# One rounding in place of two, and work moved between engines, in a post-norm transformer layer

## The chip, the cores and the metric

The kernel runs on one core of one Trainium2 chip. The metric is the device time of one execution in microseconds (us). Three runs of the kernel before gave 417.28, 417.59 and 418.12 us, median 417.59. A core has five engines that run side by side, each through its own list of instructions in order: TensorE (PE in the rows) multiplies matrices into PSUM, VectorE (DVE) and ScalarE (ACT) work on tiles, GpSimd (POOL) works on tiles in SBUF only, and SyncE (SP) issues DMAs. They wait for one another through semaphores.

## The reference

Eight sequences of 512 tokens with 128 channels, 16 heads of 8 channels. Cut to what matters:

```python
q, k, v = proj(wq, bq), proj(wk, bk), proj(wv, bv)      # x @ w.T + b
q, k = rope(q), rope(k)
att = softmax(where(causal, q @ k.T / sqrt(8), -1e10))
a = (att @ v) @ wp.T + bp
x = layernorm(x + a)                                     # (x - mean) / sqrt(var + 1e-5)
# feed-forward: rows and weights in blocks of 32, each scaled so that its
# largest magnitude is 7.5, and each element put on the FP6 (e2m3) grid
scale = max(max|block| / 7.5, 1e-30)
xd = nearest_on_grid(block / scale) * scale              # a tie takes the lower grid value
x = layernorm(x + xd @ wd.T + bias)
```

Each softmax row sums to one, so a bias on the values reaches the output as the bias times `wp.T`, the same for all tokens.

## The kernel before

**Attention.** The work goes in eight bodies, one for each sequence b. A body has four groups g of four heads, a group ten slots k; a place in the program is written (g, k). In each slot TensorE does one unit of scores for the row maxima, two groups ahead (`score_unit`, L491: `max_ps`), one bank of transposed scores for the exponentials (`softmax_bank`, L523: `exp_ps`), and in slots 0, 2 and 6 a part of the products with the values for the group before (`value_part`, L543). VectorE takes the row maxima from three PSUM banks in turn (`row_maxima`, L812), so TensorE cannot run more than three units ahead of it. ScalarE takes the exponentials (L697) from two banks in turn, GpSimd masks them (L1057). At the end of a group the maxima are turned by TensorE, copied by ScalarE and sent by DMA (`send_max_rows`, L321) into the stacked queries: the first softmax bank of the next group waits for that DMA.

**Work woven in.** The table `MISC` (L223) and the tables `ACT_AT`, `DVE_AT` and `POOL_AT` (L227 to L236) say at which (g, k) an engine takes a further step. During body b these are: the projections of q, k (for sequence b+2) and v (for b+1); the rotation and the split of q and k in three bf16 parts, which go through DRAM into stacks (`write_parts`, L334; `stack`, L345); the output projection of b-1, its residual and first normalisation (groups 1 and 2); its quantisation (groups 2 and 3); the linear layer and second normalisation of b-2 (groups 0 and 1). q and k steps end with b = 5, since there is no sequence 8.

**Value bias.** `set_values` (L801, VectorE) adds the value bias while it copies the values from PSUM.

**Normalisation.** VectorE takes mean and variance (`moments`, L869), GpSimd computes 1/sqrt(var + eps) by a power (`deviation`, L1080), VectorE the shift -mean/std (`shift`, L876), and ScalarE applies both to four tiles of 128 (`norm`, L710), with an exponential between each two.

**Quantisation.** VectorE takes the block scales (L889) at (2, 4), GpSimd divides (`over_scales`, L456: `xq`), VectorE masks out the exponent of `xq` at (2, 6) and makes two magic numbers from it at (2, 7) (`binades`, `magic`, L899 and L905). GpSimd adds and subtracts each of the two (L1093, L1097): two roundings that differ in ties only. VectorE takes the lower of them at (3, 4) (`lower`, L912), GpSimd multiplies by the scale (`dequantize`, L462), and TensorE transposes the result at (3, 8) (`turn_xd`, L584).

**The queue of SyncE.** In a body's last group, SyncE first writes the parts of k (after GpSimd's `split_lo` of k, L450, at (3, 2)) and only then sends the maxima of the next body's first group (L420 to L423).

**Start and tail.** Before the first body, ScalarE rotates and splits sequences 0 and 1, writes k's parts and issues twelve DMAs of k's stack for sequence 0. The first score unit waits for half of them. After the last body a serial tail does the last two sequences' normalisations and the last quantisation.

## Time and profile before

| | us |
|---|---|
| median of three runs | 417.59 |
| the profiled execution | 418.27 |
| its span, first to last instruction | 415.8 |

| engine | busy, us | share of the span |
|---|---|---|
| TensorE | 352.5 | 85% |
| VectorE | 332.5 | 80% |
| ScalarE | 271.9 | 65% |
| GpSimd | 257.4 | 62% |

The busy shares are averages over stages with different limits, and a TensorE that is busy by the trace need not be at its peak, since matmuls are pipelined. The profile's chain of waits follows the work that ended last back to its start: 48% of the span lies on TensorE, 23% on VectorE, 8% on ScalarE, 7% on GpSimd and 7% on DMAs. TensorE's granted clock was 1.00 from 75 us to 355 us, 0.76 in the first 35 us and 0.62 in the last 31.

### The profile page before, as it was taken

What the parts mean: (1) busy time and instruction counts of PE and PEld (TensorE: products, weight loads), DVE (VectorE), ACT (ScalarE), POOL (GpSimd) and SP (SyncE); (2) the same over time, 40 slices, a digit from 0 to 9 for tenths busy, and PEclk for the clock granted to TensorE, in tenths of its full rate; (3) what the DMA queues carried; (4) which work ended last, traced back from release to release, by engine and by line L of the source; (5) the groups of instructions that cost most, each with busy time, mean ns of one, the idle gap of its engine ahead of it and who ended that gap; (6) DMA issues with size and microseconds to landing.
All of it is one profiled execution on the core that took longest, in us unless ns stands there. A gap on an engine that the chain in (4) does not pass through costs nothing.

```text
span 415.8 us, 8171 instructions
## 1 busy us (share of the span) xinstructions
PE 352.5 (85%) x2817; PEld 185.4 (45%) x2817; DVE 332.5 (80%) x848; ACT 271.9 (65%) x526; POOL 257.4 (62%) x323
## 2 busy tenths in 40 slices
PE   3528999999979998999989997999989999988402
PEld 1213554455446543564446534554446445533301
DVE  2949988789988899789979898789978999852472
ACT  3430787677866896588757886688657766786211
POOL 7074257456894679475975689367944385449441
PEclk9857999999999999999999999999999999989855
DMA  5294621580127220661047021732056000100000
GB/s 167 88 154 109 113 26 39 121 124 5 40 73 137 39 66 8 137 104 56 11 113 133 2 65 42 149 59 66 2 116 105 27 3 2 52 10 20 0 25 25
DMA packets 27376, 27.39 MB, mean 66 GB/s; under 512 B 4072, under 2 KB 25192, under 8 KB 26664
## 3 DMA queue, kind: packets, MB, share of 16 engines
q1 hardware_dynamic: 25368, 25.31, 28.6%
q10 hardware_dynamic: 1968, 1.58, 1.9%
q8 instruction: 22, 0.36, 0.4%
q14 instruction: 18, 0.15, 0.1%
HBM read 17.96 MB, written 8.39 MB: 63 GB/s over the span
## 4 chain that ended last, share of the span: by engine, by line
PE 48%; DVE 23%; ACT 8%; DMA 7%; POOL 7%; SPq 3%; issue 3%; ACTq 1%; POOLq 0%; DVEq 0%
PE val_ps L558 12%; PE max_ps L517 11%; DVE rowmax L818 10%; PE exp_ps L538 10%; PE misc L487 5%; ACT prob L702 4%; PE max_ps L520 4%; DMA qs<-maxrow 3%; PE misc L473 3%; ACT x L714 3%; POOL rnd L1100 3%; PE misc L480 2%; POOL part L452 2%; DMA fw<-ffn_w 2%; DMA ks<-k_parts 2%
## 5 line engine op out<-in xcount | busy, mean ns | idle before, releaser
L818 DVE TENSOR_REDUCE rowmax<-max_ps 128x1 f32<-128x384 f32 (+2 forms) x448 | 214.4, 528 | 33.3 <-PE max_ps L520 30.9
L702 ACT ACTIVATE prob<-exp_ps 128x512 f32<-128x512 f32 x320 | 186.2, 595 | 76.9 <-PE exp_ps L538 74.0
L1070 POOL TENSOR_SCALAR_AFFINE_SELECT prob<-prob 128x512 f32<-128x512 f32 (+1 forms) x160 | 88.7, 557 | 114.3 <-ACT prob L702 114.0
L517 PE MATMUL max_ps<-ks,qs 128*128 128x384 bf16 (+3 forms) x512 | 126.0, 309 | 15.3 <-DMA ks<-k_parts 9.7
L538 PE MATMUL exp_ps<-qs,ks 128*128 128x128 bf16 (+3 forms) x512 | 122.2, 302 | 7.1 <-DMA qs<-maxrow 2.7
L558 PE MATMUL val_ps<-prob,val 128*32 128x512 f32 (+3 forms) x1024 | 88.9, 443 | 0.3 <-POOL prob L1070 0.3
L517 PEld LDWEIGHTS max_ps<-ks,qs 128*128 128x128 bf16 x512 | 44.2, 99 | 94.6 <-issue 45.2
L520 PE MATMUL max_ps<-causal_bf,ident_bf 128*128 128x256 bf16 (+1 forms) x320 | 82.0, 256 | 0.0
L538 PEld LDWEIGHTS exp_ps<-qs,ks 128*128 128x128 bf16 x512 | 46.3, 98 | 38.4 <-ACT prob L702 16.9
L714 ACT ACTIVATE x<-x,nmr,rstd 128x128 f32<-128x128 f32 x60 | 28.8, 487 | 18.7 <-DVE nmr L879 18.7
L520 PEld LDWEIGHTS max_ps<-causal_bf,ident_bf 128*128 128x128 bf16 x320 | 32.0, 100 | 11.6 <-issue 1.3
L558 PEld LDWEIGHTS val_ps<-prob,val 128*32 128x32 f32 x1024 | 22.2, 108 | 24.6 <-issue 20.5
L676 ACT ACTIVATE rot_b<-misc,bcol 64x512 f32<-64x512 f32 x32 | 21.9, 683 | 8.9 <-PE misc L480 5.3
L442 POOL TENSOR_TENSOR rot_a<-rot_a,rot_b 128x512 f32<-128x512 f32 x14 | 17.8, 1268 | 15.3 <-DVE rot_b L437 14.4
L480 PE MATMUL misc<-xT,wT 128*128 128x512 f32 x32 | 19.7, 710 | 8.5 <-DMA wT<-proj_wT 5.3
L1095 POOL TENSOR_TENSOR rnd<-xq,mag 128x512 f32<-128x512 f32 x15 | 19.6, 1305 | 6.4 <-DVE mag L909 4.6
L473 PE MATMUL misc<-tab,rnd 128*128 128x128 f32 x32 | 5.7, 305 | 19.1 <-DVE rnd L465 14.1
L473 PE MATMUL misc<-tab,y_raw 128*128 128x128 f32 x128 | 20.4, 283 | 1.2
L708 ACT ACTIVATE y_raw<-val_ps 128x512 f32<-128x512 f32 x32 | 19.0, 592 | 2.6 <-PE val_ps L558 2.6
L666 ACT ACTIVATE backT<-misc 128x512 f32<-128x512 f32 x16 | 9.5, 596 | 15.7 <-PE misc L473 15.7
L1100 POOL TENSOR_TENSOR rnd<-rnd,mag 128x512 f32<-128x512 f32 x15 | 19.1, 1293 | 0.1
L452 POOL TENSOR_TENSOR part<-rot_b,part 128x512 bf16<-128x512 f32 x14 | 18.3, 1308 | 0.0
(83 smaller groups left out, 364.9 us busy)
## 6 DMA issues: line engine op xcount, KB each, us to landing
ks<-k_parts SPq DMA_DIRECT2D x42, 128.0 KB, 4.7
q_parts<-part SPq DMA_DIRECT2D x24, 128.0 KB, 1.8
k_parts<-part SPq DMA_DIRECT2D x21, 128.0 KB, 1.8
qs<-q_parts SPq DMA_DIRECT2D x14, 192.0 KB
xT<-xT SPq DMA_DIRECT2D x8, 256.0 KB, 3.0
x_res<-x SPq DMA_DIRECT2D x8, 256.0 KB, 4.7
y<-x SPq DMA_DIRECT2D x8, 256.0 KB, 2.4
qs<-q_parts SPq DMA_DIRECT2D x14, 128.0 KB
```

What stands on the lines that cost most here:

```text
L452: eng.tensor_tensor(part[:, which, 2, :], rot_b[:, which, :], part[:, which, 1, :], ALU.subtract).then_inc(lo_done, 1)
L473: last = nc.tensor.transpose(use.ps[:, i * P:(i + 1) * P], src(i), ident)
L480: nc.tensor.matmul(use.ps[:, :], wT[:, w, :], xT[par][:, :], start=True, stop=True)\
L517: nc.tensor.matmul(bank[:, at:at + width], qs[par][:, p, i * P:width], ks[par][:, p, s, 0:width], start=at == 0, stop=False, skip_group_ch ...
L520: nc.tensor.matmul(diagonal, ident_bf[:, :], mask, start=False, stop=True, skip_group_check=True).then_inc(max_full, 1)
L538: last = nc.tensor.matmul(exp_ps[k % 2][:, at:at + T - j * P], ks[par][:, p, s, j * P:(j + 1) * P], qs[par][:, p, j * P:T], start=True, st ...
L558: last = nc.tensor.matmul(val_ps[32 * c:32 * c + VW, j * P:T], val[par][:, j, 4 * g + c, :], pr, start=j == 0, stop=j == 2, skip_group_che ...
L702: nc.scalar.activation(prob[g % 2][:, k, :], exp_ps[k % 2][:, :], ACT.Exp, scale=EXP_SCALE).then_inc(exp_done, 1)
L714: one = nc.scalar.activation(h[:, i, :], h[:, i, :], ACT.Identity, bias=nmr[:, which, i:i + 1], scale=rstd[:, which, i:i + 1])
L818: return V.tensor_reduce(to, scores, X, ALU.max)
L1070: G.affine_select(out=at, in_=at, compare_op=ALU.is_ge, fill=0.0, base=0, pattern=pattern, channel_multiplier=-1).then_inc(masked, 1)
L1100: less = G.tensor_tensor(rnd[:, odd, :, :], rnd[:, odd, :, :], mag[:, odd, :, :], ALU.subtract)
```

## The change

The value is lowered by half a unit in its last place (`xq - |xq| * 2**-24`) before one rounding to nearest, in place of two roundings and the lower of both. ScalarE computes the half unit at (2, 6) (`half_ulp`), GpSimd subtracts it at (2, 7) (`step_down`), VectorE makes one magic number at (2, 9), GpSimd adds and subtracts it at (3, 1). The value bias is multiplied by the output weights on TensorE once, in the start, and added to the output bias; `set_values` becomes a plain copy on ScalarE. `shift` becomes two products on GpSimd within `deviation`. GpSimd's `split_lo` of k goes from (3, 2) to (3, 3). Line numbers of the changed kernel differ by some 3 to 32 from those before.

GpSimd, from the division by the scales in group 2 to the product with the scales in group 3, in body 3, before:

```order
L459 TENSOR_TENSOR xq<-x,mxi 128x512 [waits mxi_done]
L1070 AFFINE_SELECT prob<-prob 128x2x256 [waits exp_done,masks_cast]
L447 TENSOR_TENSOR rot_b<-rot_a,part 128x512 [waits hi_done]
L1070 AFFINE_SELECT prob<-prob 128x2x256 [waits exp_done,masks_cast]
L1095 TENSOR_TENSOR rnd<-xq,mag 128x512 [waits mag_done]
L1070 AFFINE_SELECT prob<-prob 128x4x128 [waits exp_done,masks_cast]
L1095 TENSOR_TENSOR rnd<-xq,mag 128x512 [waits mag_done]
L1100 TENSOR_TENSOR rnd<-rnd,mag 128x512 [waits add_done] x2
L1070 AFFINE_SELECT prob<-prob 128x2x128 [waits exp_done,masks_cast]
L452 TENSOR_TENSOR part<-rot_b,part 128x512 [waits mid_done]
L1070 AFFINE_SELECT prob<-prob 128x2x128 [waits exp_done,masks_cast]
L465 TENSOR_TENSOR rnd<-rnd,mxs 128x512 [waits min_done]
```

and now:

```order
L462 TENSOR_TENSOR xq<-x,mxi 128x512 [waits mxi_done]
L1073 AFFINE_SELECT prob<-prob 128x2x256 [waits exp_done,masks_cast]
L450 TENSOR_TENSOR rot_b<-rot_a,part 128x512 [waits hi_done]
L1073 AFFINE_SELECT prob<-prob 128x2x256 [waits exp_done,masks_cast]
L474 TENSOR_TENSOR xq<-xq,mag 128x512 [waits ulp_done]
L1073 AFFINE_SELECT prob<-prob 128x4x128 [waits exp_done,masks_cast]
L1073 AFFINE_SELECT prob<-prob 128x2x128 [waits exp_done,masks_cast]
L478 TENSOR_TENSOR rnd<-xq,mag 128x512 [waits mag_done]
L482 TENSOR_TENSOR rnd<-rnd,mag 128x512 [waits add_done]
L1073 AFFINE_SELECT prob<-prob 128x2x128 [waits exp_done,masks_cast]
L455 TENSOR_TENSOR part<-rot_b,part 128x512 [waits mid_done]
L468 TENSOR_TENSOR rnd<-rnd,mxs 128x512 [waits rnd_done]
```

Four rounding instructions became a subtraction (L474) and two; those two, and the split of k (L455), stand one mask later. ScalarE's place for the half unit is L745 below; VectorE's side of the same stretch, from the reciprocal of the scales on (rows of maxima between left out), was:

```order
L897 RECIPROCAL mxi<-mxs 128x16 [waits mxs_done]
L818 TENSOR_REDUCE rowmax<-max_ps 128x1 [waits max_full]
L818 TENSOR_REDUCE rowmax<-max_ps 128x1
...
L902 TENSOR_SCALAR mag<-xq 128x512 [waits xq_done]
...
L908 TENSOR_SCALAR mag<-mag 128x512 [waits expo_done]
L909 TENSOR_SCALAR mag<-mag 128x512
L818 TENSOR_REDUCE rowmax<-max_ps 128x2 [waits max_full] x2
...
L852 TENSOR_TENSOR y_tok<-misc,rden 128x4x32 [waits rden_set]
L818 TENSOR_REDUCE rowmax<-max_ps 128x1 [waits max_full] x5
...
L914 TENSOR_TENSOR rnd<-rnd 128x512 [waits rnd_done]
```

and is now:

```order
L923 RECIPROCAL mxi<-mxs 128x16 [waits mxs_done]
L850 TENSOR_REDUCE rowmax<-max_ps 128x1 [waits max_full]
L850 TENSOR_REDUCE rowmax<-max_ps 128x1
...
L850 TENSOR_REDUCE rowmax<-max_ps 128x2 [waits max_full] x2
...
L884 TENSOR_TENSOR y_tok<-misc,rden 128x4x32 [waits rden_set]
L928 TENSOR_SCALAR mag<-xq 128x512 [waits down_done]
L931 TENSOR_SCALAR mag<-mag 128x512 [waits expo_done]
L850 TENSOR_REDUCE rowmax<-max_ps 128x1 [waits max_full] x5
```

The exponent mask went from the middle of group 2 to its end, and it waits for GpSimd's subtraction; the second magic number and the minimum are gone. On ScalarE the start of the program, from the write of k's parts on, now reads:

```order
L345 DMA k_parts<-part 128x512 [waits lo_done]
...
L739 ACTIVATE val<-misc 128x64x8 [waits constants_set,misc_full0]
L699 ACTIVATE rot_b<-misc,bcol 64x512 [waits q_parts_out,misc_full1]
...
L699 ACTIVATE rot_b<-misc,bcol 64x512 [waits k_parts_out,misc_full0]
...
L374 DMA ks<-k_parts 16x2x512 [waits k_parts_out,cleared_stacks]
```

The copy of the values (L739) is new there; the bank that it empties (misc 0) is the one in which TensorE then puts k of sequence 1, which the rotation that waits for `k_parts_out` reads; the DMAs of k's stack (L374) come behind it.

The diff, cut to its core:

```diff
-        bcol = sb("bcol", [P, 2])
+        bcol = sb("bcol", [P, 3])
...
-        BEFORE = {what: Use(i, (0, 0)) for i, what in enumerate(["q0", "k0", "v", "q1", "k1", "max"])}
+        BEFORE = {what: Use(i, (0, 0)) for i, what in enumerate(["q0", "k0", "v", "q1", "k1", "max", "bias"])}
...
+        def step_down(eng, b):
+            eng.wait_ge(ulp_done, b + 1)
+            eng.tensor_tensor(xq[:, :, :], xq[:, :, :], mag[:, 1, :, :], ALU.subtract).then_inc(down_done, 1)
+        def round_add(eng, b):
+            eng.wait_ge(mag_done, b + 1)
+            eng.tensor_tensor(rnd[:, 0, :, :], xq[:, :, :], mag[:, 0, :, :], ALU.add).then_inc(add_done, 1)
+        def round_sub(eng, b):
+            eng.wait_ge(add_done, b + 1)
+            eng.tensor_tensor(rnd[:, 0, :, :], rnd[:, 0, :, :], mag[:, 0, :, :], ALU.subtract).then_inc(rnd_done, 1)
...
+            def value_bias(use):
+                use.take(pe)
+                nc.tensor.matmul(use.ps[:, 0:P], bcol[:, 2:3].broadcast_to([P, P]), wT[:, WO, :], start=True,
+                                 stop=True).then_inc(use.full, 1)
...
+            def set_values(f, use, par):
+                use.filled(act)
+                nc.scalar.activation(val[par][:, :, :, 0:D], use.ps[:, :].rearrange("p (i h d) -> p i h d", i=NT, d=D),
+                                     ACT.Copy).then_inc(use.free, 1)
+            def half_ulp(b): 
+                act.wait_ge(xq_done, b + 1)
+                nc.scalar.activation(mag[:, 1, :, :], xq[:, :, :], ACT.Abs, scale=HALF_ULP).then_inc(ulp_done, 1)
...
+                if u == 5:
+                    BEFORE["bias"].filled(dve)
+                    V.tensor_tensor(brow[:, 0, :], BEFORE["bias"].ps[:, 0:P], brow[:, 1, :], ALU.add)\
+                        .then_inc(BEFORE["bias"].free, 1)
...
-            def shift(b, which, rstd_done, done):
-                dve.wait_ge(rstd_done, b + 1)
-                V.scalar_tensor_tensor(nmr[:, which, :], mv[:, which, :, 0], -1.0, rstd[:, which, :],
-                                       ALU.mult, ALU.mult).then_inc(done, 1)
...
-            def deviation(b, which, ready, mid, done):
+            def deviation(b, which, ready, mid, done, shifted):
                 gp.wait_ge(ready, b + 1)
-                G.tensor_tensor(vpe[:, which, :], mv[:, which, :, 1], eps4[:, :], ALU.add).then_inc(mid, 1)
+                G.tensor_tensor(vpe[:, which, :], mv[:, which, :, 1], eps4[:, :], ALU.add)
+                G.tensor_tensor(nmr[:, which, :], mv[:, which, :, 0], minus4[:, :], ALU.mult).then_inc(mid, 1)
                 gp.wait_ge(mid, b + 1)
                 G.tensor_tensor(rstd[:, which, :], vpe[:, which, :], half4[:, :], ALU.pow).then_inc(done, 1)
+                gp.wait_ge(done, b + 1)
+                G.tensor_tensor(nmr[:, which, :], nmr[:, which, :], rstd[:, which, :], ALU.mult).then_inc(shifted, 1)
```

In the tail the whole rounding stands on VectorE: `step_down`, `binades`, `round_add`, `round_sub` and `dequantize` in a row, with ScalarE's `half_ulp` ahead of them, behind the normalisation of sequence 6.

## Rows read from the trace of the kernel before

**Rows 1.** Windows, body 2's halves: length, busy PE, PEld, DVE, ACT, POOL, clock, DMA.

```profile
123.70:146.20 22.50, 22.49 (x190) 13.36 (x191) 19.07 (x54) 16.88 (x33) 12.29 (x18) 1.00 0.51 96
146.20:168.70 22.50, 20.06 (x164) 9.31 (x162) 20.20 (x48) 17.09 (x34) 19.97 (x23) 1.00 0.15 49
```

**Rows 2.** Chain of waits through groups 2 and 3 of body 2: start, length, what.

```profile
148.60 0.44 DVE nmr L879
...
161.99 1.27 POOL rnd L1100
...
163.62 1.57 POOL part L452
...
166.58 0.62 SPq L326
...
169.06 0.39 PE exp_ps L538
```

**Rows 3.** Timeline of TensorE there: start, length, instruction, [wait before it, releaser].

```profile
155.71 0.66 PE L473 MATMUL misc<-tab,y_raw 128*128 128x128 f32 x4
...
166.61 0.66 PE L473 MATMUL misc<-tab,rnd 128*128 128x128 f32 x4 [1.00 <-POOL rnd L465]
```

**Rows 4.** Timeline of GpSimd there.

```profile
145.12 0.20 POOL L1082 TENSOR_TENSOR vpe<-mv,eps 128x4 f32<-128x4 f32 x1
145.40 1.02 POOL L1084 TENSOR_TENSOR rstd<-vpe,half 128x4 f32<-128x4 f32 x1
...
147.85 1.16 POOL L452 TENSOR_TENSOR part<-rot_b,part 128x512 bf16<-128x512 f32 x1
...
153.64 1.05 POOL L459 TENSOR_TENSOR xq<-x,mxi 128x512 f32<-128x512 f32 x1
...
155.25 1.32 POOL L447 TENSOR_TENSOR rot_b<-rot_a,part 128x512 f32<-128x512 f32 x1
...
159.53 1.27 POOL L1095 TENSOR_TENSOR rnd<-xq,mag 128x512 f32<-128x512 f32 x1
```

**Rows 5.** Timeline of VectorE there.

```profile
154.74 0.82 DVE L902 TENSOR_SCALAR mag<-xq 128x512 uint32<-128x512 uint32 x1
...
156.78 0.85 DVE L909 TENSOR_SCALAR mag<-mag 128x512 f32<-128x512 f32 x1
...
159.71 3.14 DVE L818 TENSOR_REDUCE rowmax<-max_ps 128x1 f32<-128x512 f32 x6
163.29 0.87 DVE L914 TENSOR_TENSOR rnd<-rnd 128x512 f32<-128x512 f32 x1 [0.45 <-POOL rnd L1100]
```

**Rows 6.** Timeline of ScalarE there: the first normalisation, the copy of (2, 7).

```profile
149.07 0.49 ACT L714 ACTIVATE x<-x,nmr,rstd 128x128 f32<-128x128 f32 x1 [0.63 <-DVE nmr L879]
...
155.06 0.59 ACT L708 ACTIVATE y_raw<-val_ps 128x512 f32<-128x512 f32 x1
```

**Rows 7.** Timeline of TensorE, then of ScalarE's queue, in the start.

```profile
17.15 2.05 PE L480 MATMUL misc<-xT,wT 128*128 128x512 f32 x2 [3.13 <-DVE val L808]
...
16.44 1.36 ACTq L342 DMA_DIRECT2D k_parts<-part  x3
...
19.59 0.81 ACTq L371 DMA_DIRECT2D ks<-k_parts  x2
```

**Rows 8.** Timelines of GpSimd, SyncE's queue and TensorE at the end of body 0.

```profile
74.55 0.41 POOL L1070 TENSOR_SCALAR_AFFINE_SELECT prob<-prob 128x256 f32<-128x256 f32 x1 [0.34 <-ACT prob L702]
...
75.62 1.27 SPq L326 DMA_DIRECT2D qs<-maxrow  x2
...
79.08 0.38 PE L538 MATMUL exp_ps<-qs,ks 128*128 128x512 bf16 x1
```

**Rows 9.** Timelines of ScalarE and VectorE in the tail.

```profile
395.39 1.65 ACT L714 ACTIVATE x<-x,nmr,rstd 128x128 f32<-128x128 f32 x4 [0.39 <-DVE nmr L879]
...
397.22 0.43 DVE L902 TENSOR_SCALAR mag<-xq 128x512 uint32<-128x512 uint32 x1
...
403.76 0.69 DVE L465 TENSOR_TENSOR rnd<-rnd,mxs 128x512 f32<-128x512 f32 x1
```

More of the change, by code:

```diff
@@ L45 @@
 MAGIC_ODD = MAGIC + 0.125
+HALF_ULP = 2.0 ** -24
 EXPONENT_BITS = 0x7F800000
@@ L192, in build_layer @@
         rnd_done = sem("rnd_done")
-        min_done = sem("min_done")
+        ulp_done = sem("ulp_done")
+        down_done = sem("down_done")
         xd_done = sem("xd_done")
@@ L428, in _ @@
             store(sp, B - 2)
[L429 removed]
+            sp.wait_ge(tail_step, 2)
             store(sp, B - 1)
@@ L608, in _ @@
             turn_max(0, 0, BEFORE["max"])
+            value_bias(BEFORE["bias"])
             for u in range(SLOTS):
@@ L729, in _ @@
             write_parts(act, 0, 1)
+            set_values(0, BEFORE["v"], 0)
             swap(1, BEFORE["q1"], 0)
@@ L990, in body @@
                                     rotate_cos(b + 2, misc_use(b, name), which)
-                        if what == "v":
-                            set_values(b + 1, misc_use(b, "v"), 1 - par)
                         if what == "project":
@@ L1001, in body @@
                                 moments(b - 1, 0, st1_done, mv1_done)
-                            if (g, k) == DVE_AT["shift1"]:
-                                shift(b - 1, 0, rstd1_done, nmr1_done)
                             if (g, k) == DVE_AT["block_scales"]:
@@ L1007, in body @@
                                 binades(b - 1)
-                            if (g, k) == DVE_AT["magic"]:
-                                magic(b - 1)
-                            if (g, k) == DVE_AT["lower"]:
-                                lower(b - 1)
                         if not is_at(b, 0, 1):
@@ L1016, in body @@
                                 moments(b - 2, 1, st2_done, mv2_done)
-                            if (g, k) == DVE_AT["shift2"]:
-                                shift(b - 2, 1, rstd2_done, nmr2_done)
             for b in range(B):
@@ L1029, in _ @@
             moments(B - 2, 1, st2_done, mv2_done)
-            shift(B - 1, 0, rstd1_done, nmr1_done)
             dve.wait_ge(nmr1_done, B)
             norm_rest(0, x1)
-            shift(B - 2, 1, rstd2_done, nmr2_done)
             dve.wait_ge(tail_step, 1)
@@ L1036, in _ @@
             over_scales(dve, B - 1)
+            step_down(dve, B - 1)
             binades(B - 1)
-            magic(B - 1)
-            dve.wait_ge(mag_done, B)
-            V.tensor_tensor(rnd[:, 0, :, :], xq[:, :, :], mag[:, 0, :, :], ALU.add).then_inc(tail_step, 1)
-            dve.wait_ge(tail_step, 2)
-            V.tensor_tensor(rnd[:, 0, :, :], rnd[:, 0, :, :], mag[:, 0, :, :], ALU.subtract).then_inc(tail_step, 1)
-            dve.wait_ge(tail_step, 3)
-            lower(B - 1)
+            round_add(dve, B - 1)
+            round_sub(dve, B - 1)
             dequantize(dve, B - 1)
@@ L1048, in _ @@
             moments(B - 1, 1, st2_done, mv2_done)
-            shift(B - 1, 1, rstd2_done, nmr2_done)
             dve.wait_ge(nmr2_done, B)
@@ L1091, in bias_x1 @@
                 G.tensor_tensor(x1_bias[:, :, :], x1[:, :, :], bias, ALU.add).then_inc(x1b_done, 1)
-            def round_add(b, odd):
-                gp.wait_ge(mag_done, b + 1)
-                G.tensor_tensor(rnd[:, odd, :, :], xq[:, :, :], mag[:, odd, :, :], ALU.add).then_inc(add_done, 1)
-            def round_sub(b, odd):
-                gp.wait_ge(add_done, 2 * b + 1 + (odd if not is_at(b, B - 1) else 0))
-                less = G.tensor_tensor(rnd[:, odd, :, :], rnd[:, odd, :, :], mag[:, odd, :, :], ALU.subtract)
-                if odd:
-                    less.then_inc(rnd_done, 1)
             G.memset(qs[0][:, :, :].bitcast(F32), 0.0).then_inc(cleared_stacks, 1)
@@ L1167, in body @@
                         if not is_at(b, 0, 1) and (g, k) == POOL_AT["deviation2"]:
-                            deviation(b - 2, 1, mv2_done, vpe2_done, rstd2_done)
+                            deviation(b - 2, 1, mv2_done, vpe2_done, rstd2_done, nmr2_done)
             for b in range(B):
@@ L1173, in _ @@
             bias_residual(B - 1)
-            deviation(B - 1, 0, mv1_done, vpe1_done, rstd1_done)
-            deviation(B - 2, 1, mv2_done, vpe2_done, rstd2_done)
-            round_add(B - 1, 1)
-            round_sub(B - 1, 1)
+            deviation(B - 1, 0, mv1_done, vpe1_done, rstd1_done, nmr1_done)
+            deviation(B - 2, 1, mv2_done, vpe2_done, rstd2_done, nmr2_done)
+            gp.wait_ge(tail_step, 1)
             bias_x1(B - 1)
-            deviation(B - 1, 1, mv2_done, vpe2_done, rstd2_done)
+            deviation(B - 1, 1, mv2_done, vpe2_done, rstd2_done, nmr2_done)
 def constants(T, C):
@@ L1216 @@
         [wq[order].T, wk[order].T, wv.T, wp.T], axis=1))
-    cols = np.ascontiguousarray(np.stack([bq[order], bk[order]], axis=1))
+    cols = np.ascontiguousarray(np.stack([bq[order], bk[order], np.asarray(L0_attn_bv)], axis=1))
     rows = np.ascontiguousarray(np.broadcast_to(
```

68 lines of the change are left out of this document (30 added, 38 removed).

## Prediction

> **What bounds the kernel now.** I read the windows first, over both halves of a middle body. In groups 0 and 1 TensorE is busy 22.49 of 22.50 us; in groups 2 and 3 it is busy 20.06, while VectorE and GpSimd rise to 20.20 and 19.97 [rows 1]. So an instruction saved on VectorE is worth nothing in the first half, and in the second at most the 2.44 us that TensorE stands idle. Then I read the chain of waits through that second half. It leaves TensorE at group 2's start and runs over VectorE's shift (148.60), ScalarE's normalisations (which waited for that shift [rows 6]), the scales, the magic numbers, GpSimd's last rounding (161.99), the split of k (163.62), SyncE's write of k's parts and send of the maxima (166.58), to the softmax bank that waits for them, 169.06 [rows 2]. Last I read the engines' timelines: TensorE waits 1.00 us there for the dequantised rows, which also come from GpSimd [rows 3]. What ends last in the second half is thus GpSimd's list, fed by ScalarE and VectorE. Bodies 1 to 5 have this shape; body 6 has no q and k, body 7 no maxima behind it, body 0 no quantisation.
>
> **The change in groups 2 and 3, step by step (body 2).**
> The shift: GpSimd's first deviation ends at 145.40 + 1.02 = 146.42; two products of about 0.20 (as the sum of that size beside it) and a wait between make it ready at 146.9 [rows 4]. Before, VectorE's list held it until 149.04 [rows 2]. ScalarE's exponential of (2, 0) then no longer leaves a hole, and the four normalisations, the scales and the division come 0.63 earlier, by the wait that the first of them shows [rows 6]. `xq`, which ended at 153.64 + 1.05 = 154.69 by its row, ends at 154.05 [rows 4].
> The half unit: a ScalarE instruction of 128x512, about 0.6 (its copy from PSUM takes 0.59 [rows 6]). It finds ScalarE waiting for `xq`, ends at 154.65 and pushes the exponential of (2, 7) and the copy behind it to just where the copy was, 155.06 [rows 6]. TensorE's turn of y waited for that copy and stays at 155.71 [rows 3]: the 0.63 is spent here.
> The subtraction: GpSimd's list holds a mask, k's rest (1.32 [rows 4]; I take 1.2, since VectorE's mask no longer runs beside it) and a mask; it starts at 156.45 and takes 1.27 like the additions [rows 4], to 157.7. VectorE, without the two magic numbers and the exponent mask in mid-group, has finished the maxima and y of group 2 by 157.0 and waits 0.7 for it. Queued behind that wait are the maxima of (3, 0), for which TensorE's unit (3, 3) waits. With mask and magic (0.82 beside a GpSimd instruction [rows 5], 0.43 alone [rows 9]) they start at 159.0; they started at 159.71 [rows 5]. So the new wait costs less than what is gone.
> The rounding: GpSimd's mask of (3, 1) needs an exponential that ends at 159.2; addition and subtraction run from 159.6 to 162.1 and not to 163.26 [rows 2]. The minimum, 0.87 with 0.45 of waiting [rows 5], is gone; what is late next is this GpSimd list.
> The split of k: it is now behind the mask of (3, 3), 0.40, so starts at 162.5, not 163.62. Its row shows 1.57 [rows 2] where the minimum ran beside it, the same instruction for q 1.16 with none [rows 4]. I take 1.2: it ends at 163.7 against 165.19. SyncE's writes and sends follow unchanged, so the softmax bank starts at 167.6, not 169.06: 1.5 us a body. The dequantised rows come at 164.8 and no longer end last.
> The Trainium skill, "SBUF — State Buffer", section "Who interferes with whom", states the reason for such pairs: a VectorE instruction with two inputs in SBUF and a GpSimd instruction that reads SBUF exclude each other for a whole instruction. By that rule the 1.2 holds, since no such VectorE instruction is left beside the split; without it I would keep 1.57 and forecast 1.1 a body.
> Bounds of a body: the split at 1.57, subtraction and roundings each 0.4 slower as well (the same gap), give 1.5 - 1.6 = -0.1; TensorE's whole idle time gives 2.44. Five bodies: 7.5, from -0.5 to 12.2.
>
> **Groups 0 and 1, body 6, body 7.** ScalarE takes the copy of the values, 0.6, at (0, 7), VectorE loses it and a shift. TensorE is the bound there, ScalarE is busy 16.88 of 22.5 [rows 1], and the wait for the second shift goes: nothing. If that cover were gone, 0.6 a body. In body 6 the half unit delays y by some 0.4 and the missing minimum gives as much back: nothing, within 0.5. In body 7 two GpSimd instructions fewer stand before the last masks: 0.5.
>
> **One-off costs.** Start: k of sequence 1 waited for VectorE's values and ran from 17.15 to 19.2. Now the values are copied by ScalarE behind its write of k's parts, which ends at 16.44 + 1.36 = 17.8; so 18.45, and k is there at 20.5. ScalarE's DMAs of k's stack, on which the first score unit waits, were issued from 19.59 [rows 7] and now stand behind the rotation of that k: 20.6, 1.0 late (0 if the transfers are bound by the DMA engines anyway, 1.3 at most). The matmul of the bias and VectorE's addition, each about 0.3, lie on the serial maxima of the start: 0.6. Together -1.6, from -0.3 to -2.
> End of body 0: GpSimd is idle there, so the split of k waits for its new mask, 74.55 + 0.41, and ends at 76.15; SyncE's send goes from 75.62 to 77.5. The bank can start 2.48 later, by the spacing of 166.58 and 169.06 [rows 2], so at 80.0, and it started at 79.08 [rows 8]: -0.9.
>
> **The tail.** Ahead of the division nothing changes: two GpSimd products cost 0.3, but the scales no longer queue behind the shift of sequence 6. Then ScalarE's normalisation of sequence 6, four tiles in 1.65, moves 0.75 later and ends at 397.8 [rows 9]; the half unit behind it ends at 398.4. VectorE: subtraction 0.69, mask and magic 0.43 each [rows 9], addition, subtraction and product 0.69 each as in that product's row: 402.15, where it was 403.76 + 0.69 = 404.45 [rows 9]. 2.3, less 0.3 for the last shift's products: +2.0, from 1.4 to 2.4.
>
> **The sum.** 7.5 + 0.5 + 2.0 - 1.6 - 0.9 = 7.5 us. The span 415.8 becomes 408.3, the profiled execution's 418.27 becomes 410.8; the median of runs lies 0.68 below that execution, so 417.59 - 7.5 = 410.1 us. Differences under 0.2%, 0.8 us, cannot be told from none.
>
> **Rivals.**
> *GpSimd is slow beside VectorE everywhere, as its 1.57 is* (for it: k's rest, 1.32, beside the exponent mask; against: additions of 1.27 beside the maxima [rows 4]). Half of the range of a body is lost: 0.7 x 5 instead of 1.5 x 5, while the one-off terms cancel (0.5 + 2.0 - 1.6 - 0.9 = 0): 414.1 us; all of it, -0.1 x 5, 418.1, no change. Chance 0.21 for a time from 412.5 to 416.7, and 0.09 for no change.
> *TensorE's idle time goes wholly.* If the dequantised rows and the maxima both arrive before TensorE is there, a body gains 2.44, five 12.2: 405.4 us. For it: all three engines that feed it lose work or waits; against: by my chain the send of the maxima lands 1.2 after TensorE is ready. Chance 0.15 for under 407.
> *ScalarE becomes what TensorE waits for* (the slower side). Its place is (2, 6) and (0, 7): the half unit waits for GpSimd in front of the exponentials, and TensorE can be two banks ahead only. If `xq` is not earlier (the shift is late on GpSimd), the exponentials of (2, 7) on come 0.9 later; the copy of the values adds 0.6 less the 0.3 of idle time that ScalarE has there: 1.2 a body, 7.2 over six bodies, and the five gains vanish: 417.59 + 7.2 = 424.8. It decides from the point where ScalarE gets back less than the 0.9 it spends at (2, 6). Against: ScalarE is busy 17.09 of 22.5 in that half [rows 1]. The skill's "ScalarE: Activation LUTs", section "Rules for kernel authors", gives plain arithmetic to VectorE rather than ScalarE, which speaks for this rival; the copy of 0.59 against VectorE's 0.69 for 128x512 does not agree. Chance 0.09.
>
> **How the numbers follow.** The forecast, 407 to 412.5, has 0.46. Its own range and the neighbours up to 2 in 10 left out: 404 to 416.8. Faster by over 0.2%: 0.46 + 0.21 + 0.15 = 0.82; within: 0.09; slower: 0.09.
>
> **What would show it.** Right: bodies 1 to 5 shorter by 1 to 2 us each, VectorE's exponent mask waiting some 0.7 for GpSimd's subtraction, the split of k at 1.2, the softmax bank of each new body still waiting for the DMA of the maxima; the first score unit about 1 us later; the product with the scales in the tail 2.3 earlier against its normalisation. Wrong: exponentials after (2, 7) that TensorE waits for, a split of k that still takes 1.57, or a body that does not shorten.

## The result, and the profile after

The changed kernel takes 415.12 us (median of 20 runs, 412.81 to 416.96), the kernel before 418.21 (20 runs, 416.91 to 420.68): a ratio of 0.992, with an interval from 0.991 to 0.994. By the means, on which the ratio rests, it is faster by 3.3 us, within its interval by 2.7 to 3.8; the medians lie 3.1 apart. Forecast were 7.5. The direction holds and the time lies inside the range; the size is less than half.

Where it went is read best from the first exponential of each sequence's body, an instruction that both kernels have 40 times a body. From its starts on ScalarE's timeline, in us (the rest is body 7 and the tail):

```
                       first   body 0  body 1  body 2  body 3  body 4  body 5  body 6  rest
before                 43.74   35.75   44.65   45.35   45.37   45.38   45.38   40.38   69.78
changed                46.69   38.28   44.44   44.84   43.72   44.72   43.71   40.18   67.43
changed - before       +2.95   +2.53   -0.21   -0.51   -1.65   -0.66   -1.67   -0.20   -2.35
forecast               +1.6    +0.9    -1.5    -1.5    -1.5    -1.5    -1.5     0      -2.5
```

The steady part gains what was forecast wherever nothing disturbs it (bodies 3 and 5), and so do body 7 and the tail. The start and body 0 lose 5.5 us instead of 2.5, and bodies 1, 2 and 4 give up most of their gain. The row of differences adds up to 1.8 us, by which the two profiled executions differ; the second profile of the changed kernel, below, has bodies 2 and 4 undisturbed.

The page of the changed kernel: busy time of the engines, and the chain that ended last by engine. VectorE held 23% of that chain before and holds 7% now.

```profile
PE 345.8 (84%) x2787; PEld 185.7 (45%) x2819; DVE 312.5 (75%) x810; ACT 277.3 (67%) x542; POOL 246.4 (60%) x347
...
PE 49%; ACT 13%; POOL 11%; DMA 9%; DVE 7%; issue 6%; SPq 3%; ACTq 1%; POOLq 0%; DVEq 0%
```

The undisturbed body 3, which begins at 173.83, against body 2 of before, which began at 123.71. Windows of the changed kernel, columns as in [rows 1]: the second stretch is 21.22 us long, and TensorE idles 2.12 of it.

```profile
173.83:196.33 22.50, 22.40 (x189) 13.45 (x191) 18.21 (x51) 17.34 (x34) 12.41 (x21) 1.00 0.54 96
196.33:217.55 21.22, 19.10 (x162) 9.43 (x163) 18.73 (x48) 17.11 (x35) 19.00 (x24) 1.00 0.17 52
```

GpSimd's timeline there answers to [rows 2, 4]: the shift's second product, the subtraction, the two roundings, the split of k.

```profile
196.72 0.20 POOL L1091 TENSOR_TENSOR nmr<-nmr,rstd 128x4 f32<-128x4 f32 x1
...
206.29 1.27 POOL L474 TENSOR_TENSOR xq<-xq,mag 128x512 f32<-128x512 f32 x1
...
209.58 1.26 POOL L478 TENSOR_TENSOR rnd<-xq,mag 128x512 f32<-128x512 f32 x1
210.92 1.27 POOL L482 TENSOR_TENSOR rnd<-rnd,mag 128x512 f32<-128x512 f32 x1
...
212.52 1.17 POOL L455 TENSOR_TENSOR part<-rot_b,part 128x512 bf16<-128x512 f32 x1
```

VectorE's exponent mask, the answer to [rows 5], waits for the subtraction, 0.61 (0.7 was forecast).

```profile
207.60 0.83 DVE L928 TENSOR_SCALAR mag<-xq 128x512 uint32<-128x512 uint32 x1 [0.61 <-POOL xq L474]
```

ScalarE, the answer to [rows 6]: the first normalisation waits no more, the half unit waits 0.34 for the division.

```profile
198.40 0.48 ACT L751 ACTIVATE x<-x,nmr,rstd 128x128 f32<-128x128 f32 x1
...
204.05 0.63 ACT L745 ACTIVATE mag<-xq 128x512 f32<-128x512 f32 x1 [0.34 <-POOL xq L462]
```

TensorE, the answer to [rows 3] and the last of [rows 2]: its three waits of the body. The first is new; the second was 1.00; the third was 0.54 in body 2 of before.

```profile
205.22 0.39 PE L555 MATMUL exp_ps<-qs,ks 128*128 128x256 bf16 x2 [0.49 <-ACT prob L725]
...
214.75 0.66 PE L490 MATMUL misc<-tab,rnd 128*128 128x128 f32 x4 [0.54 <-POOL rnd L468]
...
217.55 0.39 PE L555 MATMUL exp_ps<-qs,ks 128*128 128x512 bf16 x1 [0.89 <-DMA qs<-maxrow]
```

The start, the answer to [rows 7]. ScalarE's copy of the values lets TensorE's matmul go at 18.37 instead of 17.15; in the chain of waits the transfer that the first score unit waits for starts at 23.35 instead of 21.94 and takes 7.87 instead of 6.85, and that unit starts at 31.35 instead of 28.92. First the changed kernel, then the one before:

```profile
18.37 1.19 PE L497 MATMUL misc<-xT,wT 128*128 128x512 f32 x1 [4.36 <-ACT val L739]
...
31.35 0.59 PE L534 MATMUL max_ps<-ks,qs 128*128 128x512 bf16 x1 [10.94 <-DMA ks<-k_parts]
```

```profile
23.35 7.87 DMA ks<-k_parts
```

```profile
21.94 6.85 DMA ks<-k_parts
...
28.92 0.59 PE L517 MATMUL max_ps<-ks,qs 128*128 128x512 bf16 x1 [9.72 <-DMA ks<-k_parts]
```

The end of body 0, the answer to [rows 8], in the chain of waits: mask, split, three writes of k, send, landing, softmax bank. The second write's issue takes 1.66 us; of the three writes of a middle body none takes over 0.45. In the kernel before, the three together took 1.30 here (the second fence).

```profile
77.95 0.41 POOL prob L1073
78.36 1.15 POOL part L455
...
79.57 0.33 SPq L345
...
79.94 1.66 SPq L345
...
81.64 0.43 SPq L345
...
82.12 0.62 SPq L329
...
82.78 1.73 DMA qs<-maxrow
```

```profile
74.28 1.30 SPq L342 DMA_DIRECT2D k_parts<-part  x3
```

TensorE waits 1.90 there. The windows behind it show the granted clock at 0.50, the level of 1.2 GHz, for 3.4 us in which TensorE is busy throughout.

```profile
84.55 0.39 PE L555 MATMUL exp_ps<-qs,ks 128*128 128x512 bf16 x1 [1.90 <-DMA qs<-maxrow]
```

```profile
83.00:85.40 2.40, 0.85 (x9) 0.25 (x9) 0.88 (x2) 0.43 (x1) 0.41 (x1) 1.00 0.22 79
85.40:88.80 3.40, 3.40 (x18) 0.89 (x14) 1.38 (x2) 1.18 (x3) 0.41 (x1) 0.50 0.93 164
```

In body 2, at place (1, 0), stands a wait that no middle body had before (body 4 has it too, 0.82).

```profile
141.57 0.39 PE L555 MATMUL exp_ps<-qs,ks 128*128 128x512 bf16 x1 [0.94 <-DMA qs<-maxrow]
```

The tail on VectorE, the answer to [rows 9]: the product with the scales at 401.78 instead of 403.76; counted from body 7's first exponential, 55.2 instead of 57.8, so 2.6 earlier.

```profile
398.68 0.69 DVE L474 TENSOR_TENSOR xq<-xq,mag 128x512 f32<-128x512 f32 x1 [0.70 <-ACT mag L745]
...
401.78 0.69 DVE L468 TENSOR_TENSOR rnd<-rnd,mxs 128x512 f32<-128x512 f32 x1
```

### The profile page after: what moved, and what is told of

The parts are those of the page before. It is cut to its first block, busy times and chain, and to the rows that moved or that the text cites. A ratio compares the mean times of both kernels' runs of the same rounds, so it can differ in the third digit from the quotient of the medians.

```text
span 414.0 us, 8145 instructions
## 1 busy us (share of the span) xinstructions
PE 345.8 (84%) x2787; PEld 185.7 (45%) x2819; DVE 312.5 (75%) x810; ACT 277.3 (67%) x542; POOL 246.4 (60%) x347
## 4 chain that ended last, share of the span: by engine, by line
PE 49%; ACT 13%; POOL 11%; DMA 9%; DVE 7%; issue 6%; SPq 3%; ACTq 1%; POOLq 0%; DVEq 0%
PE val_ps L575 13%; PE exp_ps L555 10%; PE max_ps L534 10%; ACT prob L725 6%; DMA qs<-maxrow 6%; PE misc L504 5%; PE max_ps L537 4%; PE misc L490 4%; DVE rowmax L850 3%; PE misc L497 3%; POOL prob L1073 2%; ACT rot_b L699 2%; SPq L345 2%; DMA ks<-k_parts 2%; POOL xq L462 2%
## 5 line engine op out<-in xcount | busy, mean ns | idle before, releaser
L1073 POOL TENSOR_SCALAR_AFFINE_SELECT prob<-prob 128x512 f32<-128x512 f32 (+1 forms) x160 | 86.9, 546 | 122.4 <-ACT prob L725 122.2
L555 PE MATMUL exp_ps<-qs,ks 128*128 128x512 bf16 (+2 forms) x510 | 121.2, 301 | 14.7 <-DMA qs<-maxrow 8.1
L534 PE MATMUL max_ps<-ks,qs 128*128 128x384 bf16 (+3 forms) x482 | 113.0, 301 | 13.5 <-DMA ks<-k_parts 10.9
L537 PE MATMUL max_ps<-causal_bf,ident_bf 128*128 128x256 bf16 (+1 forms) x320 | 81.1, 253 | 1.7 <-issue 0.2
L450 POOL TENSOR_TENSOR rot_b<-rot_a,part 128x512 f32<-128x512 f32 x14 | 16.2, 1157 | 3.2 <-ACT part L706 3.2
L841 DVE SCALAR_TENSOR_TENSOR rot_a<-misc,bcol,tab 128x512 f32<-128x512 f32 x16 | 12.0, 748 | 7.1 <-DMA fw<-ffn_w 5.8
L1089 POOL TENSOR_TENSOR rstd<-vpe,half 128x4 f32<-128x4 f32 x16 | 16.3, 1021 | 1.3
L881 DVE RECIPROCAL rden<-misc 128x16 f32<-128x16 f32 x32 | 8.0, 249 | 12.1 <-PE misc L490 12.1
```

Source lines behind the costliest of these rows:

```text
L534: nc.tensor.matmul(bank[:, at:at + width], qs[par][:, p, i * P:width], ks[par][:, p, s, 0:width], start=at == 0, stop=False, skip_group_ch ...
L537: nc.tensor.matmul(diagonal, ident_bf[:, :], mask, start=False, stop=True, skip_group_check=True).then_inc(max_full, 1)
L555: last = nc.tensor.matmul(exp_ps[k % 2][:, at:at + T - j * P], ks[par][:, p, s, j * P:(j + 1) * P], qs[par][:, p, j * P:T], start=True, st ...
L1073: G.affine_select(out=at, in_=at, compare_op=ALU.is_ge, fill=0.0, base=0, pattern=pattern, channel_multiplier=-1).then_inc(masked, 1)
```

## The experiments

My theory after this comparison: the steady gain is as forecast, and two one-off edits, the copy of the values on ScalarE and the split of k behind its mask in body 0, cost about 7 us instead of 2.5. The rivals: the missing time is chance of the transfers, or the steady gain itself is smaller. Unless said otherwise each kernel is the changed one with the edit shown, and a time is the median of four to six runs; ratios are to the kernel before.

**Values of sequence 0 copied by VectorE.**

```
 ScalarE:  write_parts(act, 0, 1)
-          set_values(0, BEFORE["v"], 0)
 VectorE:  split_lo(dve, 0, 1)
+          copy_first_values(BEFORE["v"])
```

> The changed kernel, with one part of the start undone: VectorE copies the values of sequence 0 to SBUF, where it did it before the change; everything else, the folded bias too, stays. In the changed kernel TensorE's projection of k of sequence 1 began at 18.37 us (17.15 before the change) because it waited for ScalarE's copy, and the first score matmul came 2.43 us later than before the change. Theory A (the copy's place in ScalarE's queue costs the start those 2.4 us): the first score matmul near 29.0 us, and 415.1 - 2.4 = 412.7 us, ratio to the kernel before 0.987. Rival B (the start is later for another reason, the order of ScalarE's DMA issues or chance in the transfers' time): first score matmul at 30.5 us or later, 414.5 to 415.5 us, ratio 0.991 to 0.993. Besides: theory C says that the maxima of group 1 reach TensorE late at place (1,0) in bodies 1, 2 and 4 by the chance of the transfers' time in that execution; then other bodies than 2 and 4 show that wait here. Its rival, a fixed cause in the even bodies, has it in bodies 2 and 4 again.

411.69 us, ratio 0.985 (0.983 to 0.988). Theory A holds: the first score unit starts at 28.55. Body 1, however, waited 2.75 us at (1, 0) and took 45.75, and bodies 2 and 4 show no wait there: theory C.

```profile
28.55 0.58 PE L534 MATMUL max_ps<-ks,qs 128*128 128x512 bf16 x1 [9.28 <-DMA ks<-k_parts]
...
95.51 0.39 PE L555 MATMUL exp_ps<-qs,ks 128*128 128x512 bf16 x1 [2.75 <-DMA qs<-maxrow]
```

**Split of k ahead of the mask, in body 0 alone.**

```
-if (g, k) == POOL_AT["k_lo"]:
+if (g, k) == ((3, 2) if is_at(b, 0) else POOL_AT["k_lo"]):
```

> The changed kernel, with GpSimd's last split of k put back ahead of the mask at (3,3) in body 0 alone, where no rounding stands beside it. Theory A (in body 0 the move behind the mask holds up the three writes of k and the maxima that SyncE sends behind them; TensorE waits 1.90 us there, and the granted clock falls to 0.5 for 3.4 us behind that wait): the wait at the end of body 0 falls to under 0.7 us, the clock stays at 1.0, and the first value product of body 1 comes 1.2 to 2.1 us after that of the changed kernel is taken back, 412.4 to 413.9 us, ratio 0.986 to 0.990. Rival B (the three writes took 2.50 us to issue where they otherwise take 1.3, and that is the wait; the split's place is worth only the mask's 0.4): wait about 1.5 us, 414.5 to 415.0, ratio 0.992.

411.12 us, ratio 0.984 (0.982 to 0.986): theory A, and more of it. The wait at the end of body 0 is gone (none over 0.3), the clock stays at 1.00, body 0 takes 36.21 instead of 38.28 and body 1 42.85 instead of 44.44. The three writes take 1.30 again, so rival B, by which they stay slow, falls.

```profile
77.04 1.30 SPq L345 DMA_DIRECT2D k_parts<-part  x3
78.39 1.27 SPq L329 DMA_DIRECT2D qs<-maxrow  x2
```

**The next body's first maxima sent ahead of the writes of k.**

```
+    send_max_rows(sp, b + 1, 0, ...)
     write_parts(sp, b + 2, 1)
-    send_max_rows(sp, b + 1, 0, ...)
```

> The changed kernel, with two entries of SyncE's queue exchanged at the end of each body: it sends the next body's first maxima ahead of the three writes of k, not behind them. Nothing else moves. Theory A (the bodies still end in TensorE's wait for those maxima, 0.87 to 0.91 us in bodies 1 to 5 and 1.90 in body 0, because they stand behind k's split and its three writes): these six waits go, 5 x 0.88 + 1.90 = 6.3 us, and the fall of the clock behind the longest one (0.7); k's split on GpSimd comes off the chain. 415.1 - 7.0 = 408.1 us, ratio 0.976. Rival B (the maxima themselves are ready no sooner, or the next limit stands close behind: ScalarE's exponentials and GpSimd's masks, or the maxima of group 1 at (1,0), which then wait more): less than 3 us, 412 us or more, ratio above 0.985.

407.33 us, ratio 0.975 (0.971 to 0.979): theory A. Undisturbed bodies take 42.67 instead of 43.71. TensorE's waits for the maxima, by the table of waits (sum, times, longest), first of the changed kernel, then of this one:

```profile
PE exp_ps L555 <- DMA qs<-maxrow: 8.1, 8, 1.9
```

```profile
PE exp_ps L555 <- DMA qs<-maxrow: 0.5, 1, 0.5
```

**Group 1's maxima sent ahead of the stack of q.**

```
+    send_max_rows(sp, b, 1, misc_use(b, "max", 0), par)
     if not is_at(b, B - 1):
         stack(sp, b + 1, 1 - par, 0)
-    send_max_rows(sp, b, 1, misc_use(b, "max", 0), par)
```

> The changed kernel, with two entries of SyncE's queue exchanged at the start of each body: the maxima of group 1 are sent ahead of the eight DMAs that fill the next stack of q (768 KB), not behind them; those DMAs are issued some 5 us later. Theory A (at (1,0) TensorE waits for maxima that stand behind these transfers: 0.94 us in body 2, 0.82 in body 4, hidden in the others): both waits go and none comes, 415.1 - 1.8 = 413.3 us, ratio 0.988. Rival B (the later stack then holds up the scores of the next sequence at (2,0), or the maxima of group 2): a new wait of TensorE there in every body of 1 us or more, 417 us or above, ratio 0.997 or more. Rival C (no net): the wait at the body's end takes what (1,0) gives back, 415 us, ratio 0.992.

439.43 us, ratio 1.050 (1.046 to 1.055): rival B's price and more, by another route. The wait at (1, 0) is gone. SyncE's load of the residual, `x_res`, stands behind the stack, so it is issued some 3.6 us later in a middle body than in the changed kernel, and it lands late: GpSimd waits 5.5 to 7.1 us for it in bodies 1 to 6, VectorE 3.7 to 5.3 for GpSimd, and TensorE 1.5 to 3.1 for VectorE's maxima, at (1, 9). In the changed kernel GpSimd does not wait for this load. Only bodies 0 and 6 have a wait at (2, 0), where the next sequence's scores begin (1.8 and 1.5). The rows are of body 2.

```profile
153.70 1.26 POOL L1082 TENSOR_TENSOR x_res<-x_res,brow 128x512 f32<-128x512 f32 x1 [6.73 <-DMA x_res<-x]
```

```profile
155.06 0.69 DVE L892 TENSOR_TENSOR x<-misc,x_res 128x512 f32<-128x512 f32 x1 [4.91 <-POOL x_res L1082]
```

```profile
156.47 0.39 PE L534 MATMUL max_ps<-ks,qs 128*128 128x256 bf16 x2 [2.73 <-DVE rowmax L850]
```

**The first two edits together.**

> The changed kernel with both of the earlier edits: VectorE copies the values of sequence 0, and GpSimd splits k of body 0 ahead of the mask at (3,3). All else of the change stays. The first alone brought 415.1 to 411.7 us, the second to 411.1. Theory A (two separate costs at the start, in the amounts of 3.4 and 4.0, and what is left is the gain that the prediction summed for the steady part): 415.1 - 7.4 = 407.7 us, ratio 0.975; first score matmul at 28.5 to 29.0 us, no wait of TensorE over 0.5 us at the end of body 0, clock at 1.0 in body 1. Rival B (both shift the same transfers of the start and overlap): 410 to 411 us, ratio 0.982.

409.52 us, ratio 0.978 (0.976 to 0.980), between the two: 5.6 of 7.4 us came back. Start and body 0 are as theory A has them (first score unit 29.08, body 0 36.21), but body 1 took 44.01, with 1.00 us of wait at (1, 0).

**VectorE's copy of the first values and the exchanged sends.**

> The changed kernel with VectorE's copy of the values of sequence 0 and with SyncE sending each next body's first maxima ahead of the three writes of k (the latter alone: 407.3 us). Theory A (separate places): 407.3 - 3.4 + 0.4, where the clock and (1,0) of body 1 differ, = 404.3 us, ratio 0.968, bodies of 42.67 us. Rival B (the earlier start brings the writes of the parts and the stacks of the start into each other): 406 us or more, ratio 0.972.

403.88 us, ratio 0.965 (0.963 to 0.967): theory A. It beats both kernels, and is the lowest median of all. Its bodies 2 to 5 take 42.67 or 42.68; body 1 of its profile, which is of the slowest of its six runs (407.30), 46.06, with 2.58 of wait at (1, 0) and the granted clock at 0.50 for 3.4 us behind it.

**And the step down on VectorE.** ScalarE's absolute value and GpSimd's subtraction become

```
+V.scalar_tensor_tensor(mag[:, 1], xq, -1.0, xq, ALU.mult, ALU.max)
+V.scalar_tensor_tensor(xq, mag[:, 1], -HALF_ULP, xq, ALU.mult, ALU.add)
```

> The kernel of the run with both the first values and the sends, and besides VectorE takes the step down of half a unit in two operations at place (2,7) (the absolute value by a product with -1 and a maximum; then its product with -2^-24 added); ScalarE's 0.63 us operation and GpSimd's 1.05 to 1.16 us subtraction go. Theory A (ScalarE's operation, with its 0.34 us wait for GpSimd, stands ahead of the exponential of (2,7) and costs TensorE 0.5 us there in bodies 1 to 6): that wait goes, bodies of 42.2 us instead of 42.67, 404.3 - 2.5 = 401.8 us, ratio 0.962. Rival B (the exponentials wait there anyway for their turn, or VectorE's two operations hold up the maxima of the scores): bodies within 0.15 of 42.67 or longer, 404 us or more, ratio 0.967 or more.

411.35 us, ratio 0.983 (0.981 to 0.985), 7.5 us slower than the run it builds on: rival B. Bodies 2 to 5 take 43.54 to 43.56. The wait for ScalarE goes, and two longer ones for VectorE come. Its first operation takes 1.55 us beside a GpSimd subtraction of 1.16 us, and 0.69 in the tail, where nothing runs beside it.

```profile
158.31 1.55 DVE L929 SCALAR_TENSOR_TENSOR mag<-xq 128x512 f32<-128x512 f32 x1
159.90 1.01 DVE L931 SCALAR_TENSOR_TENSOR xq<-mag,xq 128x512 f32<-128x512 f32 x1
```

```profile
161.56 0.39 PE L534 MATMUL max_ps<-ks,qs 128*128 128x512 bf16 x1 [0.82 <-DVE rowmax L852]
164.60 0.39 PE L534 MATMUL max_ps<-ks,qs 128*128 128x512 bf16 x1 [1.00 <-DVE rowmax L852]
```

**The rounding alone, the shift undone, the copies undone.** The shift's edit puts one VectorE product back at (0, 8) and (2, 0); the copies' edit moves all of `set_values` to VectorE as a plain copy. The first kernel has both edits, the others one each (one run each).

> The changed kernel with two of its three parts undone on the engines: VectorE makes the shift of both normalisations again, at its old places, and copies the values of every sequence; the rounding from a stepped-down value, the fold of the value bias and the place of k's split stay. An undisturbed middle body was 45.37 us before the change and is 43.71 with it. Theory A (of those 1.65 us the shift and the copies, that is VectorE's queue around (0,7) to (2,0), gave 0.8, seen as exponentials 0.76 us earlier at (1,0); the rounding gave the rest, in groups 2 and 3): bodies of 44.5 us. Rival B (the rounding gave nearly all; the time won in group 0 is given back by (1,6), where the exponentials of both kernels stand 0.05 apart): 43.7 to 44.0. Rival C (the rounding gave nothing by itself): 45.3.

> The changed kernel with one part undone: VectorE makes the shift of both normalisations in one operation, at its old places (0,8) and (2,0) and in the tail. Read from the length of an undisturbed middle body: 45.37 us before the change, 43.71 with it, 44.53 with the rounding alone. Theory A (the copies of the values, at (0,7), are what made the exponentials of group 0 early; the shift is nothing): 43.71 within 0.1. Rival B (the shift, on which ScalarE's normalisation at (0,8) and (2,0) waited, is the other 0.81): 44.5. The tail: the prediction put 0.4 us of its 2.0 on the shift.

> The changed kernel with one part undone: VectorE copies the values of every sequence, at its old places; the shift stays on GpSimd, the fold of the bias stays. Theory A (the copies are the 0.81 us of group 0): undisturbed middle bodies of 44.5 us, the exponential of (1,0) 12.53 us behind the body's first as before the change. Rival B (the shift is): 43.71, and 11.77. First score matmul at 27.5 to 29.1 us by both.

Times: 414.98 (ratio 0.992, 0.989 to 0.995), 417.15 and 409.95 us. Undisturbed bodies: 44.53, 44.53 and 43.73 us (45.37 before, 43.71 with all). So in a steady body the rounding is worth 0.84 of the 1.65, the shift on GpSimd the other 0.8, and the copies on ScalarE nothing: theory A of the first run holds, theory A of the shift's and of the copies' run fall. With the shift on VectorE the normalisation waits as it did in [rows 6]:

```profile
185.05 0.49 ACT L751 ACTIVATE x<-x,nmr,rstd 128x128 f32<-128x128 f32 x1 [0.61 <-DVE nmr L910]
```

**The changed kernel again.**

> The changed kernel as it is, for a second profile. Theory A (TensorE's wait for group 1's maxima at (1,0), 0.94 us in body 2 and 0.82 in body 4, comes from how long transfers took in that execution): the wait stands in other bodies or has another length, and the span moves by the sum of it. Rival B (fixed): again 0.9 and 0.8 in bodies 2 and 4. By both the wait at the end of body 0 is 1.5 us or more.

414.68 us. Theory A: bodies 2 to 5 of 43.71 to 43.74 with no wait at (1, 0), and again 1.89 at the end of body 0.

**Group 1's maxima sent by ScalarE**, on the kernel of 403.9 us.

```
 ScalarE:  max_rows(b, g + 1, misc_use(b, "max", g))
+          if g == 0: send_max_rows(act, b, 1, misc_use(b, "max", 0), par)
```

> The kernel of the run with both the first values and the sends (403.9 us), and besides ScalarE instead of SyncE sends the maxima of group 1, right behind its copy of them at (0,3), on its own DMA queue; that costs ScalarE's queue two issues of 0.62 us a body. Theory A (on SyncE's queue these maxima stand behind 768 KB for the stack of q, and that is the wait at (1,0), 2.58 us in body 1 of that run's profile): no wait at (1,0) over 0.3 us in any body, body 1 at 42.0 instead of 46.06; the median then falls by 1 to 3 us to 401 to 403, ratio 0.960 to 0.963, unless ScalarE's issues cost TensorE something. Rival B (the engines that move the data are busy whatever the queue, 0.9 of them and more in that stretch): the wait of body 1 stays over 1 us. Rival C (ScalarE's 1.27 us of issuing delays the exponentials of (0,4) to (0,6)): bodies of 43.0 us or more, 406 us, ratio 0.970.

456.26 us, ratio 1.091 (1.086 to 1.096). Rival B, and worse than it says: on their own queue the maxima take 10.92 us. SyncE, free of the send, also issued the stack of k 2 us ahead of it, so the run does not part the two causes; it shows that this move to another queue is no way around. The Trainium skill, "DMA: Bandwidth & Descriptors", section "Issuing engines are not separate DMA queues", says that DMAs of all issuing engines run on the same 16 DMA engines; the 10.92 us agree with that, but do not show it apart from the earlier stack.

```profile
193.03 10.92 DMA qs<-maxrow
```

**All copies on VectorE, timed; with the exchanged sends; with body 0's split ahead.**

> The changed kernel with VectorE copying the values of every sequence at its old places (the kernel of the single run of 409.95 us, now timed in rounds). Theory A (the copies on ScalarE cost the start 2.6 us and body 0 0.4 to 0.9, and give the middle bodies nothing, 43.73 against 43.71 us): 410.0 to 412.0 us, ratio 0.981 to 0.985. Rival B (the single run's start was lucky): 413.5 us or more, ratio 0.988 or more.

> The same with SyncE sending each next body's first maxima ahead of the three writes of k. Theory A (as with the first values alone undone, 403.9 us, less the 0.4 us that ScalarE's copy at (0,7) of body 0 costs): 403.4 us, ratio 0.964, middle bodies of 42.7. Rival B (with the copies back on VectorE its queue at (0,7) holds up the exponentials of the shorter bodies): 405 us or more.

> The changed kernel with the copies of all values on VectorE and with k's split of body 0 ahead of the mask at (3,3). Theory A (with these two undone nothing is left of the costs but the bias in the start, 0.5, and body 1's scatter at (1,0)): 417.7 - 5 x 1.65 - 2.3 of body 7 and the tail + 0.5 + 0.5 = 408.1 us, 407 to 409, ratio 0.975 to 0.979. Rival B (body 0's split shares its cost with body 1's wait, as the earlier pair of edits did, where 5.6 of 7.4 us came back): 409.5 us or more.

411.16 us, ratio 0.982 (0.979 to 0.985): theory A, so the copies on ScalarE cost the change 4 us and give the middle bodies nothing (43.73 to 43.76 where undisturbed). 404.90, ratio 0.968 (0.965 to 0.972): between the two theories, and its middle bodies are 42.67. 408.47, ratio 0.976 (0.974 to 0.979): theory A; body 0 takes 35.75 us, the very length of before. This kernel, without the two one-off edits, gains 9.9 us; the forecast without its one-off costs was 10.0.

## Why the prediction was wrong

The steps that failed are the two one-off costs, both mis-sized, and what they bring behind them: SyncE's writes of k at the end of body 0 did not "follow unchanged" (2.53 us lost in body 0, 0.9 forecast), ScalarE's later DMAs of k's stack cost the start more than their late issue (2.95, 1.6 forecast), and body 1 was counted at its full 1.5 (0.21 measured).

**The five bodies, 1.5 each: the mechanism right, the sum not reached.** Counted from a body's first softmax bank, the steps of GpSimd's chain are met: the subtraction at 32.7 (measured 206.29 - 173.83 = 32.46), the additions at 35.9 (35.75), the split at 38.8 (38.69) with 1.2 (1.17), the bank at 43.9 (43.72); the gain of the undisturbed bodies is 1.65. By the runs the gain has two sources of about equal size, the earlier shift and the shorter rounding. But body 1 gained 0.21: the clock fell behind the wait of body 0, and it was 1.3 us short of its term in both profiles of the changed kernel (44.44 and 44.47). In the run with the shift on VectorE the wait of body 0 is 1.63, the clock stays at 1.00 behind it, and body 1 gains 0.93, no less than that kernel's steady bodies (0.84). I had summed five equal bodies without asking what body 1 starts from.

**Groups 0 and 1: nothing, right, and the copies likewise.** The exponential of (1, 0) comes 0.76 us earlier, and by (1, 6) all but 0.05 is given back. What I missed: this takes the slack from group 1's maxima. They are sent 5.11 us behind the first exponential of bodies 2 to 5 in both kernels, and the exponential that needs them now stands at 11.77 instead of 12.53. Where they land later, TensorE waits.

**The start, -1.6: wrong in size, measured -2.95.** The bias took 0.5 of the 0.6 (first score unit to first exponential bank, 14.92 instead of 14.41). The other 1.0 became 2.4: the first DMA issue is 0.92 late as forecast, but the fifth ends 1.41 late, and the transfer behind it took 1.02 longer. The bound of 1.3 came from issue times alone. In the kernels that leave the first copy to VectorE the first score unit starts at 27.6 to 29.5 us; in those with ScalarE's copy at 30.7 to 32.4. Why the transfer takes longer is open. In all six profiles with ScalarE's copy SyncE's load of x, 256 KB, goes out 0.2 to 0.5 us ahead of the sixth of ScalarE's DMAs, in the eleven others more than 1.1 us behind it; no run moved that load by itself.

**The end of body 0, -0.9: the step that failed is "SyncE's writes and sends follow unchanged".** The prediction says it of the middle bodies, where it held, and carries it over to this end. The split came where I put it, right behind the mask, and took 1.15; then the three writes took 2.50 instead of 1.30, and so by this alone the send was 1.2 us later than forecast. In the trace's list of transfers one of 16 KB on an instruction queue runs from 79.84 for 1.38 us, under the slow issue (the view of DMA from 79.5 to 81.5: queue, packets, MB, share); before, the like stood at 77.02, when SyncE's send was already out. In all 13 profiles with the split behind the mask one of these writes took 1.2 to 1.7 us, with such a transfer under it; in the four with the split ahead, the kernel before among them, none did. In each of the 13 the slow write ended 0.37 to 0.39 us behind the end of that transfer, so its length follows the transfer's. A send of maxima need not be stretched so: in the kernel of 408.47 us one, from 76.93, lies wholly under such a transfer (76.92 to 78.51) and takes its usual 0.62. No run here changed that transfer by itself, so why the write waits for it stays open.

```profile
q8 instruction: 1, 0.02, 4.3%
```

Body 0 lost 0.46 more behind (0, 7), where ScalarE's copy delays the exponentials and I had put nothing; with the copies and the split both undone body 0 is 35.75 again.

**The rest.** Body 6: -0.20, forecast 0. Body 7 and the tail: 2.35 of 2.5.

**The sum, mended.** 7.5 less 1.35 (start), 1.63 (body 0) and 1.29 (body 1) is 3.2 us; the medians lie 3.1 apart. That close a fit is partly luck: the sum leaves out the 0.15 by which the undisturbed bodies beat their term, the 0.2 of body 6, and the waits at (1, 0), which cost bodies 2 and 4 of the first profile 0.99 and 0.84 of their terms and the second profile nothing.

**The rivals.** *GpSimd slow beside VectorE* would give 414.1, close to the time measured, but is refuted: the split takes 1.17, the roundings 1.26. That the time lies inside the range is luck: it lies where this rival put it. The rule of the Trainium skill that the prediction weighed ("SBUF — State Buffer", "Who interferes with whom") agrees with two rows: the 1.17, with no such VectorE instruction beside it, and the 1.55 against 0.69 of the step down on VectorE. *TensorE's idle time goes wholly*: no, 2.12 us of it stay, though 1.0 of that goes with two entries of SyncE's queue exchanged. *ScalarE becomes what TensorE waits for*: the waits at (2, 7), 0.5, are there as described and were missed by my forecast that y's turn stays; the softmax bank at the body's end still came as early as forecast, so they did not lengthen the body by what the sum counted.

**Open.** What sets the landing at (1, 0) in body 1: TensorE waited there from 1.0 to 3.0 us in eight profiles of kernels that start early, and not over 0.3 in the kernel before, in the one of 408.47 us, or in those that start late. It may be why runs of one kernel scatter by 5 us (402.56 to 407.71 with the copies on VectorE and the sends exchanged).

## What to carry to other kernels

Price the first pass of a pipelined loop by itself: the same change that gains 1.65 us in a steady body lost 2.5 in body 0, where the engine that gained had been idle and a queue behind it had not. Undo a bundle's parts one at a time: two of these three carried the whole gain of a steady body, the third only cost (the bias on TensorE, and the split's place in the steady bodies, were not undone). Where TensorE still waits for a small send, look first at what stands ahead of it in the issuing queue; exchanging two entries took 7.8 us off the changed kernel, more than the change itself had (in a steady body 1.0 against 1.65; most of the rest is the wait of body 0 and the clock behind it). Look as well at what the exchange pushes back: the residual's load behind the stack cost 24 us.

## What the runs showed of the hardware

The send of maxima, 4 KB each, took 1.73 us at the end of body 0, 6.32 behind the stack of q (body 2), 7.96 in body 1 of the kernel of 403.9 us, and 10.92 on ScalarE's queue. One issue of a DMA on SyncE took 1.66 us where its like took 0.43, and ended 0.37 us behind a transfer on an instruction queue. A wait of 1.90 us cost more than itself: the granted clock fell to 0.50 for 3.4 us behind it, as it did behind the wait of 2.58 in the kernel of 403.9 us. Other waits had no such fall: 1.55 and 1.98 us in the kernel with the rounding alone, and 2.75 in the first experiment. So the length of the wait alone does not tell.
